# Two programs of a transformer kernel joined into one, with feed-forward tile 0 placed between the last steps of the attention ahead of it

**Trace summary.** How to read it: one execution, slowest core, us unless ns; L and a number is a source line. 1 busy time by engine, 2 the same in 40 slices (tenths; PEclk the granted TensorE clock), 3 DMA queues, 4 the chain that set the end, 5 groups by cost and what they waited for, 6 DMA issues and landing times. The chain is left out here.

```text
span 713.8 us, 17716 instructions
## 1 busy us (share of the span) xinstructions
PE 666.6 (93%) x6648; PEld 341.0 (48%) x6648; DVE 577.5 (81%) x957; ACT 486.1 (68%) x869; POOL 371.2 (52%) x360
## 2 busy tenths in 40 slices
PE   6999999999997777789999998999999999987997
PEld 2454544454555565444444444444444444434643
DVE  7888888989745678679999889889889889867455
ACT  4878866666725666576767657888888888865440
POOL 3010118867614675441212367898888898743234
PEclk9999999999998999999999999999999999999999
DMA  7366977987515233014342420000000000025506
GB/s 209 98 142 182 281 233 145 212 190 156 114 24 154 62 79 83 13 36 80 59 85 55 76 42 1 0 2 0 2 1 0 2 1 1 1 45 106 89 1 235
DMA packets 109495, 58.90 MB, mean 83 GB/s; under 512 B 93860, under 2 KB 93860, under 8 KB 109412
## 3 DMA queue, kind: packets, MB, share of 16 engines
q1 hardware_dynamic: 108660, 57.25, 34.3%
q10 hardware_dynamic: 752, 0.52, 0.2%
HBM read 32.00 MB, written 4.19 MB: 51 GB/s over the span
## 5 line engine op out<-in xcount | busy, mean ns | idle before, releaser
L1485 POOL TENSOR_TENSOR query_qn<-query_eq,query_rq 128x1024 f32<-128x1024 f32 x64 | 121.9, 1904 | 27.6 <-DVE query_rq L1403 25.7
L709 ACT ACTIVATE keys_ek<-keys_psK,keys_mk 128x512 f32<-128x512 f32 x128 | 86.8, 683 | 38.1 <-DVE keys_mk L564 36.5
L1394 DVE TENSOR_REDUCE query_mq<-query_psQ 128x16 bf16<-128x1024 f32 x64 | 76.4, 1194 | 20.3 <-PE query_psQ L1584 20.3
L564 DVE TENSOR_REDUCE keys_mk<-keys_psK 128x2 f32<-128x1024 f32 x64 | 77.7, 1217 | 7.3 <-PE keys_psK L765 7.0
L1400 DVE TENSOR_REDUCE query_lq<-query_eq 128x16 f32<-128x1024 f32 x64 | 77.2, 1207 | 1.7 <-ACT query_eq L1505 1.6
L1505 ACT ACTIVATE query_eq<-query_psQ 128x1024 f32<-128x1024 f32 x64 | 65.7, 1026 | 15.4 <-PE query_psQ L1598 14.3
L1609 PE MATMUL query_psX<-all_ident,query_qn 128*128 128x128 f32 x512 | 69.9, 280 | 0.9 <-POOL query_qn L1485 0.8
L776 PE MATMUL keys_psT<-all_ident,keys_ek 128*128 128x128 f32 x512 | 70.0, 280 | 0.0
L788 PE MATMUL keys_psG<-keys_eT,keys_cT 128*64 128x512 f32 x256 | 69.1, 617 | 0.9 <-issue 0.9
L776 PEld LDWEIGHTS keys_psT<-all_ident,keys_ek 128*128 128x128 f32 x512 | 54.8, 141 | 27.8 <-issue 20.4
L1609 PEld LDWEIGHTS query_psX<-all_ident,query_qn 128*128 128x128 f32 x512 | 54.9, 141 | 25.7 <-issue 22.9
(11 more groups left out here) (279 smaller groups left out, 1392.8 us busy)
## 6 DMA issues: line engine op xcount, KB each, us to landing
all_cf<-in_ctx_dram SPq DMA_DIRECT2D x31, 256.0 KB, 3.7
all_ring<-in_L_ffn_w_down_dram SPq DMA_DIRECT2D x8, 688.0 KB, 4.9
all_ring<-in_L_ffn_w_gate_dram SPq DMA_DIRECT2D x10, 512.0 KB, 4.8
all_ring<-in_L_ffn_w_up_dram SPq DMA_DIRECT2D x10, 512.0 KB, 4.4
all_x_res<-in_x_dram SPq DMA_DIRECT2D x4, 1024.0 KB, 7.0
out_dram<-all_x_res SPq DMA_DIRECT2D x16, 256.0 KB, 2.2
att_w_nat<-in_L_ffn_W_dram SPq DMA_DIRECT2D x4, 256.0 KB, 3.4
all_ring<-in_L_ffn_w_gate_dram SPq DMA_DIRECT2D x2, 192.0 KB, 4.6
```

The lines of the kernel that those rows point to most:

```text
L564: dve.tensor_reduce(mk[:, c, :], psK[c % 2][:, :, :], X, ALU.max, negate=True).then_inc(mk_ok, 1)
L709: act.activation(ek[t % 2][b][:, c, :], psK[c % 2][:, b, :], ACT.Exp, bias=mk[:, c, b:b + 1], accum_out=le[t % 2][:, b, c:c + 1]).then_inc ...
L1394: dve.tensor_reduce(mq[g % 2][:, :, 0:HEADS], psQ[g % 2][:, :, :].rearrange("p b (h d) -> p b h d", d=D), X, ALU.max, negate=True).then_in ...
L1485: pool.tensor_tensor(qn[m % 2][:, :, :], eq[m % 3][:, :, :], rq[m % 2][:, :].unsqueeze(2).broadcast_to([P, 2 * HEADS, D]), ALU.mult).then_ ...
```

**Starting point.**

- time, median of three: 718.3 us (715.42 to 718.55)
- profiled execution: own time, span: 715.61 us, 713.8 us
- mean granted TensorE clock: 0.994
- busy share: TensorE, VectorE, ScalarE, GpSimd: 93%, 81%, 68%, 52%
- attention, 215 to 225 us: TensorE busy, granted clock: 6.45 of 10 us, 0.66
- attention, 235 to 284 us: TensorE, VectorE busy: 37.68, 36.19 of 49 us
- end of attention, 284 to 304 us: TensorE, VectorE busy: 15.12, 13.98 of 20 us
- feed-forward, 330 to 400 us: TensorE, VectorE busy: 70.00, 66.46 of 70 us
- start of the query side, 425 to 440 us: TensorE, VectorE busy: 13.09, 13.41 of 15 us

**Computes.**

```python
x = x + L0_xattn(layernorm(x), ctx, ctx, Wq, bq, Wk, bk, Wv, bv, Wo, bo)  # q, k, v: 64x64 products; softmax over 64; 8 heads
x = x + L0_ffn(layernorm(x), w_gate, w_up, w_down, ...)
x = x + L1_xattn(layernorm(x), ctx, ctx, ...)   # softmax over ctx positions for keys; its "context" matrix needs ctx alone
x = x + L1_ffn(layernorm(x), ...)

def L0_ffn(x, ...):
    beta = mean(abs(x), -1)
    xq = clip(round(x * SQRT7 / (beta + EPS)), -8, 7) * beta
    gate, up = xq @ ternary(w_gate).T, xq @ ternary(w_up).T
    h = up * square(relu(gate))
    gamma = max(abs(h), -1)
    hq = clip(round(h * 127 / (gamma + EPS)), -128, 127) * gamma / 127
    return hq @ ternary(w_down).T
```

**Modification.** The attention becomes a class of parts, as the feed-forward already was, and keys, attention, feed-forward and query side are emitted into one program, so the barrier at the border is gone. The drain of attention tile 15 is spread into the first feed-forward tile: TensorE runs `up(0)`, then the last two product groups of attention tile 15, then `up(1)`. The dummy products at the border go. VectorE's and ScalarE's last attention steps (statistics of tiles 14 and 15, result of tile 15) stand between pieces of feed-forward tiles 0 and 1, and the initial work of the query side comes after feed-forward tile 4. The context load runs two tiles ahead of its step, and the load of tile 2 stands before the wait for the key side and before the late weights. In the query side, the statistics of the last three feed-forward tiles move from slots 5, 6, 8 to 9, 13, 17, and the batch that needs them from slot 12 to 18. The part left out below turns functions of the program into methods, renames, and moves semaphores to a longer-lived scope.

```diff
 # Attention0.on_sync
-            key.on_sync(sp)
-            sp.wait_ge(key.M_ok, TILES)
             for i in range(TILES):
-                if i >= 2:
-                    sp.wait_ge(v_ps, i - 1)
-                    load_context0(sp, a, k, i)
+                if i + 2 < TILES:
+                    sp.wait_ge(v_ps, i + 1)
+                    load_context0(sp, a, k, i + 2)
+                if i == 0:
+                    sp.wait_ge(key.M_ok, TILES)
                 for n in range(i * late_each, min(i * late_each + late_each, len(loads))):
 ...
 # Attention0.on_vector (on_scalar alike: the loop ends after TILES steps)
-            for i in range(TILES + 2):
-                if i < TILES:
-                    shifted(i)
+            for i in range(TILES):
+                shifted(i)
                 if 0 <= i - 2:
                     stats(i - 2)
 ...
 # Attention0.on_tensor
-            for i in range(TILES + 1):
-                if i < TILES:
-                    scores(i)
+            for i in range(TILES):
+                scores(i)
                 if i == 1:
                     pe.wait_ge(key.M_ok, TILES)
-                if i == TILES:
-                    idle_products(pe, k, psQK[:, 0, :], 8)
                 if i > 0:
                     projected(i - 1)
 ...
-            idle_products(pe, k, psQK[:, 0, :], 14)
 ...
 # FeedForward
+        begin_x, act_x, end_x = row_rstd(k, 2, slice(FORE_FF, TILES), lambda e: e.wait_ge(att.mv_ok, TILES))
 ...
         def on_gpsimd(pool):
             begin_x(pool)
             end_x(pool)
+            pool.wait_ge(att.ab_ok, TILES)
             sums_s(pool)
 ...
-        def on_vector(dve):
+        def on_vector(dve, prepare):
             result, stats, gated, scales = vector_parts(dve)
-            for p in range(2):
-                dve.memset(hq[p][:, FF:FFC * P], 0.0).then_inc(pad_ok, 1)
+            row_stats, row_result = att.vector_parts(dve)[1], att.vector_parts(dve)[3]
+            dve.wait_ge(att.row_ok, 6)
             for i in range(TILES):
                 u = i - 3
                 for n in range(NB):
+                    if n == 1 and i == 0:
+                        row_stats(TILES - 2)
+                    if n == 2 and i == 1:
+                        dve.wait_ge(att.ab_ok, TILES)
+                        for p in range(2):
+                            dve.memset(hq[p][:, FF:FFC * P], 0.0).then_inc(pad_ok, 1)
                     if n == 2 and i + 2 < TILES:
                         quantise(dve, k, i + 2)
                     gated(i, n)
 ...
+                if i == 0:
+                    row_result(TILES - 1)
+                    row_stats(TILES - 1)
                 scales(i)
                 if i == 0:
                     inverse_s(dve)
+                if i == 4:
+                    prepare()
 ...
         def on_scalar(act):
             gate, rounded = scalar_parts(act)
-            act_x(act)
-            act.wait_ge(pad_ok, 2)
+            heads, values, projected, exponentials, deviation = att.scalar_parts(act)
             for i in range(TILES):
                 for n in range(NB):
                     gate(i, n)
+                    if i == 1 and n == 0:
+                        deviation(TILES - 1)
+                        act_x(act)
+                if i == 0:
+                    projected(TILES - 1)
+                    deviation(TILES - 2)
+                if i == 1:
+                    act.wait_ge(pad_ok, 2)
                 if i > 0:
                     rounded(i - 1)
 ...
         def on_tensor(pe):
             up, down = tensor_parts(pe)
+            projections, values, scores, projected, outputs = att.tensor_parts(pe)
+            pe.wait_ge(att.sh_ok, TILES)
+            pe.wait_ge(att.v_ok, TILES)
             for i in range(TILES):
                 up(i)
+                if i == 0:
+                    projected(TILES - 1)
+                    outputs(TILES - 1)
+                if i == 2:
+                    pe.wait_ge(att.x_ok, TILES)
                 if i >= 2:
                     down(i - 2)
 ...
 # query side
-        REAR_SLOT, FORE_SLOT = 12, 46
+        REAR_SLOT, FORE_SLOT = 18, 46
         RESULT = {0: TILES - 3, 2: TILES - 2, 4: TILES - 1}
-        ROW_STATS = {5: TILES - 3, 6: TILES - 2, 8: TILES - 1}
+        ROW_STATS = {9: TILES - 3, 13: TILES - 2, 17: TILES - 1}
 ...
-            for p in range(2):
-                dve.memset(mq[p][:, :, :], 0.0).then_inc(init_ok, 1)
-            dve.tensor_tensor(gbo[:, :], k.g8[:, :], k.bo1[:, :], ALU.mult).then_inc(init_ok, 1)
 ...
+            key.on_vector(dve)
+            att.on_vector(dve)
+            ff.on_vector(dve, prepare)
```

More of the change, by code:

```diff
@@ L867, in load_context0, with __init__ @@
     sp.dma_start(k.ctx_n[i % 2][:, :], nat[i]).then_inc(k.ctx_in[i % 2], 16)
-def keys_and_attention0(nc, a, k, key):
-    with ExitStack() as ctx:
-        s = Scope(nc, ctx, "att0")
+class Attention0:
+    def __init__(self, nc, a, k, s, near, key):
         late = k.late = Shared()
@@ L897, in keys_and_attention0 @@
         (xn_ok, qk_ps, qk_ok, v_ps, v_ok, s_ps, mx_ok, sh_ok, ex_ok, sm_ok, rs_ok, pn_ok, w_ps, wp_ok, o_ps, x_ok,
-         st_ok, mv_ok, ab_ok, row_ok, scaled_ok, whi_ok, wlo_ok, w_in) = (s.sem(n) for n in (
+         st_ok, mv_ok, ab_ok, row_ok, scaled_ok, whi_ok, wlo_ok, w_in) = (near.sem(n) for n in (
              "xn_ok qk_ps qk_ok v_ps v_ok s_ps mx_ok sh_ok ex_ok sm_ok rs_ok pn_ok w_ps wp_ok o_ps x_ok "
@@ L904, in keys_and_attention0, with on_sync @@
         sums_s, inverse_s, products_s = row_scales(k, 0, slice(0, FORE_FF))
-        block = s.block()
         loads = later_loads(nc, a, k)
         late_each = 4
-        @block.sync
-        def _(sp):
-            ctx.enter_context(nc.allow_non_contiguous_dma(reason="256 numbers"))
+        def on_sync(sp):
             def turn(o):
                 sp.wait_ge(wlo_ok, o + 1)
+                wait(sp, w_in, 32 * o)
                 sp.dma_start_transpose(k.WT_hi[:, :, o * P:(o + 1) * P], late.w_hi[o % 2][:, :]).then_inc(w_in, 16)
                 sp.dma_start_transpose(k.WT_lo[:, :, o * P:(o + 1) * P], late.w_lo[o % 2][:, :]).then_inc(w_in, 16)
-            key.on_sync(sp)
-            sp.wait_ge(key.M_ok, TILES)
             for i in range(TILES):
-                if i >= 2:
-                    sp.wait_ge(v_ps, i - 1)
-                    load_context0(sp, a, k, i)
+                if i + 2 < TILES:
[3 more added lines that the diff above has]
+                    sp.wait_ge(key.M_ok, TILES)
                 for n in range(i * late_each, min(i * late_each + late_each, len(loads))):
@@ L934, in _, with on_gpsimd @@
             sp.wait_ge(k.late_in, 16 * k.n_weights)
-        @block.gpsimd
-        def _(pool):
+        def on_gpsimd(pool):
             def normed(i):
@@ L941, in normed @@
                                    ALU.mult).then_inc(xn_ok, 1)
-            key.on_gpsimd(pool)
             pool.wait_ge(nmean_ok, 1)
@@ L969, in _, with vector_parts @@
                     later_rows(pool, k, row_ok, i - ROW_STEP)
-        @block.vector
-        def _(dve):
+        def vector_parts(dve):
             def stats(t):
@@ L1001, in result, with on_vector @@
                                          op0=ALU.add, op1=ALU.add).then_inc(x_ok, 1)
-            key.on_vector(dve)
+            return shifted, stats, sums, result
+        def on_vector(dve):
+            shifted, stats, sums, result = vector_parts(dve)
             dve.wait_ge(nmean_ok, 1)
             dve.wait_ge(key.two_in, 16 * 8)
-            for i in range(TILES + 2):
-                if i < TILES:
-                    shifted(i)
+            for i in range(TILES):
+                shifted(i)
                 if 0 <= i - 2:
                     stats(i - 2)
-                if i < TILES:
-                    sums(i)
-                if 0 <= i - 1 < TILES:
+                sums(i)
+                if 0 <= i - 1:
                     result(i - 1)
@@ L1020, in _, with scalar_parts @@
                     quantise(dve, k, 1)
-        @block.scalar
-        def _(act):
+        def scalar_parts(act):
             def heads(i):
@@ L1052, in deviation, with on_scalar @@
                                accum_out=k.xabs[:, t:t + 1]).then_inc(ab_ok, 1)
-            key.on_scalar(act)
+            return heads, values, projected, exponentials, deviation
+        def on_scalar(act):
+            heads, values, projected, exponentials, deviation = scalar_parts(act)
             act.wait_ge(key.two_in, 16 * 8)
@@ L1057, in _ @@
             values(0)
-            for i in range(TILES + 2):
-                if 0 <= i - 1 < TILES:
+            for i in range(TILES):
+                if 0 <= i - 1:
                     projected(i - 1)
-                if i < TILES:
-                    exponentials(i)
+                exponentials(i)
                 if i + 1 < TILES:
@@ L1070, in _, with tensor_parts @@
                     act_x(act)
-        @block.tensor
```

(56 more changed lines are left out.)

**After the run.** Faster: a run takes 1.4% less time than it did.

The changed kernel takes 708.67 us (706.53 to 709.1), against 718.42 for the kernel before on the same chip: a ratio of 0.986, 95% interval 0.982 to 0.990. The spans of the profiled executions are 704.7 and 713.8 us, so there are 9.1 us to place.

| from, to | before | after | difference |
|---|---|---|---|
| start of the span, scores of attention tile 0 | 211.65 | 212.02 | +0.4 |
| there, last products (`outputs`) of attention tile 14 | 83.44 | 79.52 | -3.9 |
| there, first `down` of the feed-forward | 24.58 | 19.79 | -4.8 |
| there, first group of turned queries | 103.2 | 103.1 | -0.1 |
| there, last group of turned queries | 210.6 | 209.9 | -0.7 |

The account below looks back on a forecast made before the run. The prediction took TensorE to set the pace behind both places. It summed 2.4 + 4.2 = 6.6 us, kept 6.3, and predicted 712.0 us, range 707.5 to 716.5.

Parts of the forecast that it names:

- both terms of the forecast's sum: TensorE's wait for the context load at attention tile 2, 2.4 us, and the earlier first `down` behind attention, 4.2 us.
- 0.3 us taken off without a reason: The gains summed to 6.6 us, of which the prediction kept 6.3.
- The border: Between attention and feed-forward: `up(1)` starts 6.0 us earlier, late row scales give part back, first `down` gains 4.2 us.
- The stall forecast for TensorE's third `up`: At feed-forward `up(2)`: VectorE's reciprocal for the row scales precedes its gating of tile 1, stalling TensorE about 2 us.
- The attention: At attention tile 2: context load issued ahead of late weights lands in time, 2.4 us go; nothing counted for the clock.
- VectorE's moved work fits in its slack: VectorE's work moved by the change, some 3 us, was claimed to fit in that engine's slack.
- The later statistics in the query side: In the query side: moving the statistics later may help by under 1 us.
- The strongest way to end slower: First feed-forward tiles: gaps without dummies halve TensorE's clock, late row scales hold up tile 4; about 722 us, slower 0.07.

**Why the forecast held, and which of its terms were mis-sized.**

The forecast was 712.0 us, within 707.5 to 716.5; the kernel took 708.67. It lies inside the range, about 3 us faster than the point: both terms of the forecast's sum came out larger than forecast, a small gain that the sum left out came on top, and the sum had 0.3 us taken off without a reason. The main cause of the gain is that TensorE no longer stands idle, or fills its time with dummy products, at two places: at the border of attention and feed-forward, where feed-forward tile 0 now fills the gap, which gave 4.8 us, and in the attention, where it waited for context loads, which gave 3.9. Together that is 8.7 of the 9.1 us between the profiled spans.

- **The border, forecast 4.2 us, measured 4.8.** The forecast was that `up(1)` starts 6 us earlier, counted from the last products of attention tile 14, and that late row scales give some 2 us back. `up(1)` came 6.1 us earlier and 1.3 were given back by the first `down`. The cause was right, the row scales that wait for attention tile 15, but they came about 1 us sooner than forecast. The stall forecast for TensorE's third `up`, 2 us, was 0.80, and behind it the first `down` had to wait 1.93 us anyway. What held that `down` was GpSimd: its rounding of tile 0 stands in its queue behind the sums for the row scales and started 1.7 us after its own scale was ready. The forecast had put this rounding 4 us earlier than before, and it came 4.9 earlier.
- **What at the border pays.** With attention tile 15 drained whole first, in one program without a barrier, the kernel took 712.1 us, 3.4 more than with the change; with dummy products in the gap as well, which kept the clock there, 712.3 us, of which 1.7 us go to a first `down` that ran at a granted clock of 0.62 behind them. In the traces, from the last products of attention tile 14 to the first `down`, it took 24.6 us before, 23.0 with the joined program, drain and dummies, and 19.8 with the change. So at this mark some 1.6 us go with the joining, that is, with the barrier and the dummy products ahead of it, and 3.2 with the order; no run keeps the barrier alone, so its own share is not shown. ScalarE's queue has a part in the 3.2: drained first, the deviation of tile 15 and two short steps of the row scales stand ahead of the first gate, which starts 2.9 us after `up(0)` begins; placed after a gate of tile 1, they hold nothing of tile 0, and that gate starts after 1.25 us. The difference, 1.7 us, would be half of the 3.2; that is a subtraction, as no run moves ScalarE's steps alone.
- **The attention, forecast 2.4 us, measured 3.9: the term that was mis-sized most.** The forecast counted the longest wait for a context load alone, 2.42 us. The list of waits before had two, 3.1 us together, and what the order of loads does to the tiles behind tile 2 was not looked at. With the old load order put back alone, the stretch from the scores of attention tile 0 to the last products of tile 14 took 84.0 us again, against 83.4 before and 79.5 with the change; with tile 2 alone loaded ahead it took 80.7, with 1.7 us of waits left, the first for tile 3. So in the traces the whole 3.9 us hang on the load order, 2.7 of them on tile 2; where the 0.8 us beyond the two waits lie is not shown. The times say less: the old order costs 2.1 us by the medians (710.8 against 708.7, with executions from 708.9 to 712.9 and from 706.5 to 709.1), which is nearer to the 2.4 forecast.
- **VectorE's moved work fits in its slack.** Right: from the first `down` to the first turned queries it takes 103.1 us, and 103.2 before. So what the border gave reached the query side.
- **The later statistics in the query side, forecast under 1 us and left out of the sum.** 0.7 us in the trace: one wait for VectorE's maximum went from 1.08 to 0.26 us, and came back to 1.08 when the statistics were put back to their old slots. The time of that run, 708.70 us, does not show it.
- **The strongest way to end slower was a clock that falls in the new gaps.** With the change the granted clock was 1.00 at every stretch from 285 to 305 us, since `up(0)` fills the gap in which the kernel before ran dummies. The danger was real, though: with the drain first and no dummies the clock fell to 0.50 and 0.52 for the 6 us behind a gap of 2.9 us, which cost 0.8 us at the first `down`.
- **What stays open.** The marks add up to the 9.1 us between the two profiled spans; the medians differ by 9.75, and the 0.6 between is less than the executions spread (706.5 to 709.1 and 715.4 to 720.7). But put back one at a time, the load order costs 2.1 us by the medians, the drain 3.4 and the old slots nothing, 5.5 of the 9.75. For the rest there are the marks of single traces and no run of its own.

**What to carry to other kernels.**

Where one stage drains into the next, put independent work of the next stage between the last dependent steps, and do so on every in-order engine, not only on the one that looks idle. Here a statistic and what hangs on it, ahead of the first gate in ScalarE's queue, held that gate 1.7 us longer, and sums ahead of the first rounding in GpSimd's queue still hold the first `down` of the changed kernel. The useful products also held the clock for which dummies had been paid. Read a wait from its total and its count, not from its longest case, and ask which loads wait next once one is moved ahead: with tile 2 alone ahead, TensorE waited for tile 3. Issue the load that the next step waits for ahead of bulk loads that nothing needs yet.

**What the runs showed of the hardware that was not expected.**

The clock at attention tile 2 differs between traces of the same instructions. The changed kernel and the one with attention tile 15 drained first have the same code up to there, and the same waits of 1.16 and 0.57 us; in the first the groups ran at the slow level (0.87, 1.03 and 1.14 us, shown above), in the second they did not (timeline of TensorE of the second):

```profile
217.52 0.70 PE L1109 MATMUL att_psWO<-all_wT,att_pn 64*64 64x64 f32 x32 [0.57 <-POOL att_pn L949]
218.15 0.61 PE L1072 MATMUL att_psQK<-all_bias_rows,all_ones 128*128 128x512 bf16 x2
218.69 0.69 PE L1080 MATMUL att_psQK<-all_wT,all_ring 64*64 64x64 f32 x32
```

From the scores of tile 1 to those of tile 2 it took 6.16 us in the first and 4.73 in the second. Of the four kernels with the new load order two, the changed one and the one with the old slots of the query side, took 6.16 and the two with the drain first 4.73. Each was traced once, so whether this is chance or hangs on the program is not shown. Most of the 1.4 us does not last either: up to the last products of tile 14 the two slow ones took 79.5 and 79.6 us, the two others 79.2 and 78.9. A difference in one step of one trace is thus no gain of the code before a mark further on shows it.
